# The second attention of a kernel with four sub-layers, with values, denominators and head norms turned so that features lie on partitions

**Trace summary.** How to read it: one execution, slowest core, us unless ns; L and a number is a source line. 1 busy time by engine, 2 the same in 40 slices (tenths; PEclk the granted TensorE clock), 3 DMA queues, 4 the chain that set the end, 5 groups by cost and what they waited for, 6 DMA issues and landing times.

```text
span 981.1 us, 18496 instructions
## 1 busy us (share of the span) xinstructions
PE 843.2 (86%) x6718; PEld 706.9 (72%) x6718; DVE 693.7 (71%) x1516; ACT 376.6 (38%) x732; POOL 394.0 (40%) x548
## 2 busy tenths in 40 slices
PE   5888989888869886778888969898999999999994
PEld 4777777676657675666777748777888888788883
DVE  5568878878457762898655466578888775877875
ACT  2144343343343272333333335455555644222220
POOL 3123323333243227777777471666664321100000
PEclk9699999999789997999999976879888978999996
DMA  7000000000000036999998352210110000000001
GB/s 257 1 2 12 13 1 12 13 12 13 12 11 1 22 100 191 306 278 305 308 301 255 114 181 83 59 49 27 53 54 27 0 1 1 1 0 22 22 1 43
DMA packets 59383, 77.65 MB, mean 79 GB/s; under 512 B 9746, under 2 KB 51997, under 8 KB 59304
## 3 DMA queue, kind: packets, MB, share of 16 engines
q1 hardware_dynamic: 32040, 40.92, 13.3%
q0 software_dynamic: 9856, 18.92, 6.8%
q10 hardware_dynamic: 17408, 16.78, 4.9%
HBM read 61.88 MB, written 23.07 MB: 87 GB/s over the span
## 4 chain that ended last, share of the span: by engine, by line
PE 31%; DVE 13%; POOL 8%; issue 8%; DMA 5%; ACT 3%; POOLq 0%; DVEq 0%; ACTq 0%
POOL work L529 5%; DMA work<-xnd,rows_at 4%; PE S L931 3%; PE S L946 3%; PE S L948 3%; PE S L947 3%; PE ZO L1505 2%; DVE work L1553 2%; PE T L1505 2%; DVE st L1545 2%; POOL attn_w L545 1%; PE ZO L1418 1%; PE S L1285 1%; PE ZO L1420 1%; PE ZO L1419 1%
## 5 line engine op out<-in xcount | busy, mean ns | idle before, releaser
L529 POOL DMA_INDIRECT work<-xnd,rows_at x128 | 132.8, 1038 | 51.0 <-issue 33.9
L446 POOL TENSOR_SCALAR veps<-mv 128x2 f32<-128x2 f32 (+1 forms) x63 | 15.5, 246 | 284.3 <-DVE mv L1548 284.0
L455 POOL TENSOR_SCALAR_AFFINE_SELECT work<-work 128x256 f32<-128x256 f32 x128 | 52.9, 438 | 127.2 <-ACT work L650 127.2
L1985 DVE TENSOR_TENSOR work<-work,S 64x256 f32<-64x256 f32 x128 | 54.2, 424 | 55.9 <-ACT work L785 53.2
L650 ACT ACTIVATE work<-S 128x768 f32<-128x768 f32 x64 | 51.6, 811 | 101.6 <-PE S L1020 101.6
L946 PE MATMUL ZO<-parts 128*128 128x256 f32 x224 | 72.4, 323 | 21.1 <-DVE parts L1587 7.1
L946 PE MATMUL S<-xr,parts 128*128 128x512 f32 x192 | 84.2, 439 | 0.8 <-issue 0.8
L947 PE MATMUL S<-xr,parts 128*128 128x512 f32 x192 | 78.1, 407 | 0.0
L948 PE MATMUL S<-xr,parts 128*128 128x512 f32 x192 | 78.0, 406 | 0.0
L769 ACT ACTIVATE work<-S 128x512 f32<-128x512 f32 x64 | 38.2, 597 | 96.3 <-PE S L1285 89.3
L947 PE MATMUL ZO<-parts 128*128 128x256 f32 x224 | 67.3, 301 | 0.0
(11 more groups left out here) (329 smaller groups left out, 2350.7 us busy)
## 6 DMA issues: line engine op xcount, KB each, us to landing
yd<-work ACTq DMA_DIRECT2D x64, 256.0 KB, 4.5
raw<-in_experts SPq DMA_DIRECT2D x74, 192.0 KB
work<-in_experts SPq DMA_DIRECT2D x36, 192.0 KB, 3.9
lg_all<-in_experts SPq DMA_DIRECT2D x18, 192.0 KB, 4.0
xnd<-attn_w SPq DMA_DIRECT2D x8, 256.0 KB, 2.1
shd<-work SPq DMA_DIRECT2D x8, 256.0 KB, 2.4
work<-xnd,rows_at POOLq DMA_INDIRECT x128
raw<-in_ffn SPq DMA_DIRECT2D x2, 1024.0 KB, 6.0
```

What stands on the lines that cost most here:

```text
L455: last = pool.affine_select(out=diagonal, in_=diagonal, compare_op=ALU.is_ge, fill=0.0, base=0, pattern=[[0, 2], [1, P]], channel_multipli ...
L529: pool.indirect_dma_start(xg[:, i % RING, b, :], None, xnd[:], bass.IndirectOffsetOnAxis(ap=rows_at[:, 2 * i + b:2 * i + b + 1], axis=0), ...
L1985: last = dve.tensor_tensor(hx[64 * half:64 * half + 64, i % 2, :], sgx[64:128, i % 2, :], S[2 + i % 2][64:128, 0:256], ALU.mult)
```

**Old kernel.**

| | before |
|---|---|
| time, median of 3 | 981.8 us (981.02 to 982.95) |
| the profiled execution | 983.11 us, span 981.1 us |
| PE busy | 843.2 us (86%) |
| DVE busy | 693.7 us (71%) |
| ACT busy | 376.6 us (38%) |
| POOL busy | 394.0 us (40%) |
| stretch 701 to 729 us: PE, DVE, ACT, POOL busy | 26.23, 23.57, 15.83, 18.53 us of 28 |
| the same stretch: granted clock | 0.87 |

**Reference program.**

```python
f_log = jax.nn.log_sigmoid(f_t)
m_new = jnp.maximum(f_log + m, i_t)
F = jnp.exp(f_log + m - m_new)
I = jnp.exp(i_t - m_new)
C_new = F[..., None, None] * C + (I[..., None] * k_t)[..., :, None] * v_t[..., None, :]
n_new = F[..., None] * n + I[..., None] * k_t
h_num = jnp.einsum('bhd,bhdv->bhv', qs, C_new)
qn = jnp.einsum('bhd,bhd->bh', qs, n_new)
denom = jnp.maximum(jnp.abs(qn), jnp.exp(-m_new)) + EPS
h = h_num / denom[..., None]
...
hn = (h32 - mu) * jax.lax.rsqrt(var + EPS)
...
h_out = jax.nn.sigmoid(o_preact) * h_norm
y = h_out @ Wout.T
```

**Change tried.** The values of four heads are now the stationary operand (32 columns each, in the four column groups of the array), and the weights `wt` move, so numerators come out with features on partitions in Z. Denominators come in the same layout in O, from 32 stationary columns of ones. The lower bound of the denominator, exp(-m), is spread over the same layout by a product with a selection matrix (`bound_rows`), the sums of squares by a product with a block matrix of 1/32 (`head_sums`), and the power -1/2 is now Ln and Exp on ScalarE (`head_roots`). The transposes of the normed heads and their copy out go away, as do GpSimd's operations on denominators and norms. The output gate's projection is turned in the same way. The weights have six buffers instead of four.

```diff
-        v1 = view([P, 2, H1, DV1 + 1])
-        eo = view([P, 2, D])
+        v1 = view([P, 2, H1, DV1])
+        eo = view([P, KC, T])
...
-            def denominators(b, cp):
-                pool.wait_ge(s["c_den"], b + 1)
-                cp(pool.tensor_scalar(den, den, HEAD_EPS, None, ALU.add))
-                cp(pool.tensor_tensor(den, den, den, ALU.mult))
-                cp(pool.tensor_scalar(den, den, HEAD_EPS * DV1, None, ALU.mult))
-            def head_event(b, cp):
-                pool.wait_ge(s["c_hv"], b + 1)
-                cp(pool.tensor_tensor(hv, hv, den.rearrange("p t h -> p (t h)"), ALU.add))
-                cp(pool.tensor_scalar(hv, hv, 1.0 / DV1, None, ALU.mult))
-                pool.tensor_tensor(hv, hv, mhalf[:], ALU.pow).then_inc(s["c_hr"], 1)
+            def bound_parts(b, cp):
+                pool.wait_ge(s["c_scan"], b + 1)
+                if b:
+                    pool.wait_ge(s["c_emr"], b)
+                cp(pool.tensor_copy(gM[0:H1, :], gm))
+                pool.tensor_tensor(gM[32:32 + H1, :], gm, gM[0:H1, :], ALU.subtract).then_inc(s["c_gmr"], 1)
...
-                act.activation(v1[:, :, :, 0:DV1].rearrange("p t h e -> p (t h) e"),
-                               S[2][:].rearrange("p (h e) -> p h e", e=DV1), ACT.Copy).then_inc(s["c_v"], 1)
...
-            def state_bounds(b):
-                act.wait_ge(s["c_gcol"], b + 1)
-                act.activation(em, S[1][:, 16:32].rearrange("p (a b) -> p a b", b=H1), ACT.Exp).then_inc(s["c_em"], 1)
-            def squares(b):
+            def state_bounds(b, first=False):
+                act.wait_ge(s["c_emr"], b + 1)
+                if not first:
+                    act.wait_ge(s["c_d2"], b)
+                act.activation(emT, halves(T0 if first else S[1]), ACT.Exp).then_inc(s["c_em"], 1)
+            def squares(b, first):
                 act.wait_ge(s["c_pv"], b + 1)
-                act.activation(sq.rearrange("p t (h e) -> p t h e", e=DV1), both_rows[:, :, :, 0:DV1], ACT.Square
-                               ).then_inc(s["c_sq"], 1)
+                if not first:
+                    act.wait_ge(s["c_ho"], b)
+                act.activation(rT, halves(O), ACT.Abs).then_inc(s["c_sq"], 1)
+                act.activation(sqT, halves(Z), ACT.Square).then_inc(s["c_sq"], 1)
+            def squared_denominators(b):
+                act.wait_ge(s["c_den"], b + 1)
+                act.activation(rT, emT, ACT.Square, bias=tiny, scale=HEAD_EPS ** 0.5).then_inc(s["c_d2"], 1)
+            def head_roots(b):
+                act.wait_ge(s["c_ad"], b + 1)
+                act.activation(rT, rT, ACT.Ln).then_inc(s["c_ol"], 1)
+                act.wait_ge(s["c_ol"], b * 2 + 2)
+                act.activation(rT, rT, ACT.Exp, scale=-0.5).then_inc(s["c_hr"], 1)
...
-                state_bounds(b)
+                else:
+                    head_roots(b - 1)
+                    state_bounds(b)
+                act.wait_ge(s["c_gcol"], b + 1)
...
-                        head_rows_copy(b)
...
+                if first:
+                    state_bounds(b, True)
                 if not last:
                     gate_functions(b + 1)
-                squares(b)
+                squares(b, first)
                 output_sigmoid(b)
+                squared_denominators(b)
                 if not first:
                     final_input_copy(b - 1)
                 if not last:
                     act.wait_ge(s["c_eo"], b + 1)
                     projections_out(b + 1)
-            def head_rows_copy(n):
-                act.wait_ge(s["c_hoT"], n)
-                act.activation(hT, halves(T0), ACT.Copy).then_inc(s["c_hoTc"], 1)
+                else:
+                    head_roots(b)
...
-                    last = project(S[3][:, t * D:(t + 1) * D], xnT, wog1, t)
+                for g in range(2):
+                    for c in range(KC):
+                        last = pe.matmul(S[3][:, g * T:(g + 1) * T], wog1[:, c, g * P:(g + 1) * P], xnT[:, c, :],
+                                         start=(c == 0), stop=(c == KC - 1))
                 last.then_inc(s["c_vog"], 1)
+                if not first:
+                    head_sums(b - 1)
                 queries_keys(b, 0)
                 if first:
                     queries_keys(b, 1)
-                gate_columns(b)
+                gate_columns(b, S[1] if first else T1)
+                if not first:
+                    bound_rows(b, S[1])
                 decays(b, 0)
                 if not first:
+                    pe.wait_ge(s["c_gcol"], b + 1)
                     queries_keys(b, 1)
+            def bound_rows(b, bank):
+                pe.wait_ge(s["c_gmr"], b + 1)
+                hold(pe, "turn_t")
+                for g in range(2):
+                    last = pe.matmul(bank[:, g * T:(g + 1) * T], sel4[:, g, :], gM, start=True, stop=True)
+                last.then_inc(s["c_emr"], 1)
+            def head_sums(b):
+                pe.wait_ge(s["c_sq"], b * 2 + 2)
+                hold(pe, "turn_t")
+                pe.matmul(O, same_head[:], sqT.rearrange("p g t -> p (g t)"), start=True, stop=True
+                          ).then_inc(s["c_ss"], 1)
...
-            def gate_columns(b):
+            def gate_columns(b, bank):
                 pe.wait_ge(s["c_gates"], b + 1)
                 hold(pe, "turn_t")
-                for i, src in enumerate((gG, gm)):
-                    for t in range(2):
-                        o = (2 * i + t) * H1
-                        last = pe.transpose(S[1][:, o:o + H1], src[:, t * P:(t + 1) * P], ident[0:H1, 0:H1])
+                for t in range(2):
+                    last = pe.transpose(bank[:, t * H1:(t + 1) * H1], gG[:, t * P:(t + 1) * P], ident[0:H1, 0:H1])
                 last.then_inc(s["c_gT"], 1)
...
-            def scores1(b, pair):
+            def scores1(b, pair, first):
                 heads = (2 * pair, 2 * pair + 1)
                 if pair:
                     pe.wait_ge(s["c_w"], b * H1 + 2 * pair)
+                elif first:
+                    pe.wait_ge(s["c_gcol"], b + 1)
                 else:
                     pe.wait_ge(s["c_em"], b + 1)
...
-            def values1(b, h):
-                pe.wait_ge(s["c_w"], b * H1 + h + 1)
-                o = h * (DV1 + 1)
-                w = wt[h % 4]
-                pe.matmul(Z[:, o:o + 33], w[:, 0:128], v1[:, 0, h, :], start=True, stop=True)
-                pe.matmul(O[:, o:o + 33], w[:, 128:256], v1[:, 0, h, :], start=True, stop=False)
-                return pe.matmul(O[:, o:o + 33], w[:, 256:384], v1[:, 1, h, :], start=False, stop=True)
+            def values1(b, g, first):
+                pe.wait_ge(s["c_w"], b * H1 + 4 * g + 4)
+                if g == 0 and not first:
+                    pe.wait_ge(s["c_ho"], b)
+                hold(pe, "turn_t")
+                for what in range(2):
+                    for half in range(2):
+                        for j in range(4):
+                            h = 4 * g + j
+                            side = ones32 if what else v1[:, half, h, :]
+                            last = pe.matmul((Z, O)[what][32 * j:32 * j + 32, g * T + half * P:(g + 1) * T], side,
+                                             wt[h % 6][:, 256 * half:(384 if half else 256)],
+                                             start=(g == 0 and half == 0), stop=True, skip_group_check=True)
+                return last
...
-                for p in range(H1 // 2 + 1):
-                    if p < H1 // 2:
-                        if p:
-                            decays(b, p)
-                        scores1(b, p)
-                    if p == 0 and not first:
-                        head_rows(b)
-                    if p == 3 and not (first or last):
-                        gates(b + 1)
+                for p in range(H1 // 2):
                     if p:
-                        values1(b, 2 * p - 2)
-                        last_mm = values1(b, 2 * p - 1)
+                        decays(b, p)
+                    scores1(b, p, first)
                     if p == 1 and not first:
                         output_rows(b)
+                    if p == 2:
+                        values1(b, 0, first)
                     if p == (3 if first else 2) and not last:
                         input_transposes1(b + 1)
-                    if p == 4 and first:
+                    if p == 3 and first:
+                        bound_rows(b, T0)
+                    if p == 3 and not last:
                         gates(b + 1)
+                last_mm = values1(b, 1, first)
...
-            def head_rows(n):
+            def output_rows(n):
 
                 pe.wait_ge(s["c_ho"], n)
                 pe.wait_ge(s["c_xall"], n)
-                transposes(hn, T0).then_inc(s["c_hoT"], 1)
-            def output_rows(n):
-                pe.wait_ge(s["c_hoTc"], n)
                 for t in range(2):
...
```

(112 more changed lines are left out.)

**Estimate beforehand.** The prediction took a chain of waits alternating between TensorE and VectorE in the second attention as the bound. About 5 us per loaded sequence, 25 us for five, was put at 20 us in all, giving 1001 us, range 984 to 1014.

**Outcome.** Run time went up by 1.7%.

The changed kernel took 998.46 us in the median of 9 runs (992.41 to 1004.17), the kernel before 981.93 us in 10 runs of the same session (977.64 to 985.36). The ratio is 1.017, with a 95% interval of 1.0142 to 1.0198: slower by 16.5 us. The profiled execution of the changed kernel took 994.64 us, with a span of 992.8 us.

A forecast was written before the change was run, and what follows sets the result against it.

The forecast's parts named there:

- The value products: Second attention, end of a sequence: four heads in column groups cost about the same as the last two heads' 701.52 to 704.29.
- The squares' product: Added on the path between sequences: moves 512 float32 columns, half of a row of eight 256-column records, about 0.9 us.
- The first weights: Hand-over to the next sequence: weights of the first pair, finished at 715.96 before, should come about 3.5 us later.
- the slack of about one microsecond: Hand-over before the next sequence's first scores: the old order was estimated to have about one microsecond of slack.
- The variances: After the squares' product, VectorE adds them in 0.68 us, ahead of ScalarE's Ln, Exp and bounds' Exp.
- VectorE's two products: Behind the first pair of weights: two full products, 1.4 us, where one lay in idle time.
- TensorE's saving: In the two last sequences, about 3 us saved on TensorE should nearly pay for the delay.
- The other way that the forecast names: Lighter TensorE list and GpSimd's power off the path: every sequence gains about 2 us, 968 us; faster has chance 0.16.
- the five loaded sequences: Second attention, sequences carrying expert sums: about 5 us lost in each, 25 us for five.
- an allowance: Over the whole kernel: 20 us put in all, as waits already there will take up part.

**Why the prediction was right, and where its terms were off.**

The forecast was 1001 us in a range of 984 to 1014, slower with a chance of 0.79. The changed kernel took 998.46 us against 981.93.

The main cause of the outcome: turning the heads put the previous sequence's head norms into the path from one sequence to the next. With features on partitions the norms need a TensorE product of the squares, a VectorE addition, and Ln and Exp on ScalarE. In ScalarE's list these stood ahead of the next sequence's bounds, for which its first scores wait. With the Ln and Exp moved behind the bounds and the first two decays, and nothing else changed, the kernel took 985.28 us: 13.2 of the 16.5 us. The second cause is one more VectorE product of 0.7 us behind the first weights of every sequence. With it formed early, in VectorE's idle time, the kernel took 992.97 us, 5.5 us less. With both it took 978.36 us, a ratio of 0.9984 to the kernel before, whose interval of 0.9964 to 1.0005 holds 1.

In what follows the hand-over is the time from VectorE's last pair of weights of one sequence to its first pair of the next, and VectorE's part is the remainder of the period. A loaded sequence is one of the five (1 to 5) in which VectorE also adds up expert outputs.

Point by point:

- The value products would cost as much as before at the end of a sequence, four heads in column groups against two heads without. Right: 2.78 us in the chain after, 2.77 us before. What TensorE saved elsewhere (its busy time fell by 24 us over the kernel) lay under VectorE's part.
- The squares' product would take 0.9 us. It took 0.86 us.
- The first weights would come about 3.5 us later in each sequence. Too large: the hand-over grew by 2.36 us from sequence 3 to 4. The forecast's terms here (0.9 for the squares, 0.68 for the variances, twice 0.6 for Ln and Exp, 0.6 for the bounds) add up to 3.4 us, and the slack of about one microsecond that it names beside them was not taken off. That taking it off gives 2.4 us is in part chance, for the traces make up the 2.36 us in another way. The wait for both weights of the last pair added 0.56 us, which the forecast does not have. The squares' product added 0.86 us. From the start of the first half of queries and keys to the first weights it took 5.37 us before and 7.19 us after, 1.82 us more. And the projections took 0.91 us less: before, their 16 records ran partly at the low clock and took 4.37 us (granted clock 0.81); after, they took 3.46 us (two groups of eight of 1.73 us).
- The variances would follow the squares' product. They began 3.9 us after its end (708.52 and 712.39 us), because in VectorE's list they stand behind the next sequence's key copies and another operation. The squares' product delays them by way of the queries and keys behind it on TensorE. No run moved the variances ahead.
- VectorE's two products would add 1.4 us. VectorE's part of sequence 4 grew by 1.10 us. With the hand-over that makes 3.5 us instead of 5. Between the last pairs of sequences 2 and 3 the step was 27.68 us before and 31.46 us after.
- In the two last sequences, which carry no expert sums, TensorE's saving was to pay for the delay nearly in full. Wrong, and no row of a trace stood behind the saving of 3 us: from the last pair of sequence 5 to that of sequence 6 the step grew from 24.82 to 30.70 us, and the next one from 26.94 to 29.25 us. The output projection of the old sequence waits for the head product and stands ahead of later decays in TensorE's list. In sequence 6 it now also ran at the low clock: 1.81 us before, 3.78 us after. In sequence 7 it was at the low clock in both kernels, 3.57 and 3.78 us.
- Not in the forecast at all: GpSimd's gathers for sequence 3, no longer behind the norms of sequence 0, started 7.9 us ahead of sequence 1's first weights instead of 0.5, and a VectorE wait of 6.94 us in sequence 1 shrank to 0.27 us. With the gathers held back it was 4.43 us again and the kernel took 1002.72 us.
- Not in the forecast either: the hand-over from sequence 0 to 1 grew by 5.6 us, more than any other. The trace shows the next sequence's gates waiting on TensorE behind a new product for the bounds, and this behind GpSimd; no run tested it.
- The other way that the forecast names, a lighter TensorE list that makes every sequence 2 us shorter, did not come: of the seven steps from last pair to last pair only the one from sequence 0 to 1 became shorter, by 0.5 us.

So the total came out near the forecast in part because errors offset each other. For the five loaded sequences it had 25 us; from the last pair of sequence 0 to that of sequence 5 the traces have 12.8 us more than before. For the last two it had next to nothing; they cost 8.2 us. And 25 us were cut to 20 for waits that are there already, an allowance with no row behind it. That the sum of 20 us came within 4 us of the measured 16.5 us is therefore partly luck. The main mechanism, the norms between the squares' product and the next bounds and the two products behind the first weights, was named in the forecast, and the experiments confirmed it.

The chain of the changed kernel in sequence 6 shows the term that was missed most (L2125 and L2126 are the head products, L942 in T the output projection):

```profile
778.36 0.61 DVE work L2125
779.00 0.70 DVE work L2126
779.70 0.04 issue
779.75 3.78 PE T L942 x8
...
785.88 2.72 PE ZO L1459 x32
788.60 0.95 PE T L936 x4
```

In the kernel before, the same stretch of the chain:

```profile
772.75 0.22 PE ZO L1420 x2
772.98 1.81 PE T L931 x8
...
777.33 0.22 PE ZO L1420 x2
777.55 0.48 PE T L925 x4
```

The granted clock of these two stretches and of the value products behind the first, by windows (stretch, its length, busy time of TensorE, its weight loads, VectorE, ScalarE and GpSimd, clock as a share of 2.4 GHz, DMA). The changed kernel:

```profile
779.90:783.20 3.30, 3.30 (x8) 2.52 (x9) 3.09 (x10) 0.00 (x0) 0.14 (x1) 0.50 0.00 0
786.00:788.50 2.50, 2.50 (x32) 1.20 (x26) 2.47 (x5) 0.00 (x0) 0.81 (x2) 0.50 0.00 0
```

The kernel before:

```profile
773.00:774.70 1.70, 1.70 (x10) 1.40 (x10) 1.67 (x6) 0.00 (x0) 0.51 (x2) 1.00 0.00 0
```

The same eight records take 0.23 us each at 2.4 GHz in one and 0.47 us at 1.2 GHz in the other. Before, TensorE came to them from value products, at the full clock. After, it came to them from three waits, with short work between them: 1.75 us for the bounds' Exp, 0.49 us for decays and 0.47 us for the head product. The value products behind them ran at the low clock too (2.79 us in TensorE's timeline, against 1.51 us for the same 32 records in sequence 4).

Which of the waits goes with the fall is shown by the kernel with the bounds ahead of the norms. TensorE's timeline in the changed kernel, the last column with the idle time before:

```profile
776.57 0.68 PE L1443 MATMUL S<-parts 32*128 32x256 f32 x8 [1.75 <-ACT work L820]
779.75 3.78 PE L942 MATMUL T<-attn_w,work 128*128 128x256 f32 x8 [0.47 <-DVE work L2126]
```

And with the bounds ahead of the norms:

```profile
776.36 0.68 PE L1443 MATMUL S<-parts 32*128 32x256 f32 x8
779.55 1.99 PE L942 MATMUL T<-attn_w,work 128*128 128x256 f32 x8 [0.65 <-DVE work L2126]
```

There the wait for the bounds is gone, the wait for the head product is still there, and the output projection ran at the full clock. The same holds in sequence 7: 3.78 us in the changed kernel behind a wait of 1.67 us for the bounds, 1.99 us without that wait. With the gate product early alone the wait for the bounds stayed, at 1.54 us, and the output projection of sequence 6 took 3.33 us. So the low clock in the last two sequences came with the same wait that lengthened the hand-overs. Part of what moving the norms gave back is clock.

**What to carry to other kernels.**

Before work is moved from the busiest engine to others, look at which engine's list the moved steps enter and what stands behind them there. Here TensorE was relieved of 24 us, and the kernel lost 16.5 us, mostly because two steps of 0.63 us and what they wait for stood ahead of the next sequence's first step. Placing the two behind it gave back 13 us. A layout change and the order of the lists should be judged apart: in a better order, with one product formed early, the same layout cost nothing against the kernel before. It was not shown to be neutral by itself, as it also carries the gain of the earlier gathers. And look at what the removed steps had held up: GpSimd's root of 16 columns had kept eight gathers waiting, and behind them a layer norm's root.

**What the runs showed of the hardware.**

Column groups came near their full factor on float32 data. In sequence 4 of the changed kernel 32 records of value products, half of 256 columns and half of 128, took 1.51 us at the full clock (TensorE's timeline: start, duration, line, first shape, count):

```profile
723.04 1.51 PE L1459 MATMUL ZO<-work 128*32 128x256 f32 x32
```

Eight records of 256 columns over the whole array took 1.73 us (0.216 us each) at the same clock. The 32 records equal 24 of these in columns, which would take 5.2 us one after another; 5.2 / 1.51 is 3.4. The Trainium skill, "TensorEngine Tiling (Array Packing)", section "Theoretical Speedup", gives up to four times for a dimension of 32 or less. This trace comes near it. In the chain at the low clock the new form took 2.78 us for four heads, and the old one 2.77 us for two.

GpSimd's power of 16 columns took 2.93 us (kernel before, at 710.00 us), while Ln and Exp of 512 columns on ScalarE took 0.63 us each. So the turned form's roots are not slow in themselves; their place was.

Eight gathers occupied GpSimd's list from 622.01 to 632.68 us in the kernel before, about 1.3 us each. A layer norm's root of 0.7 us, which stands behind them in the list, began at 633.88 us.

Eight records of 256 columns took 1.99 us in one order of ScalarE's list and 3.78 us in another, the second behind a wait of 1.75 us that the first does not have. The value products behind them took 1.96 and 2.72 us. So the lower clock cost 2.6 us more on top of that wait.
